# Routed rows of a feed-forward layer: which of gathers, scatters and plain transfers carries them, and when attention begins

## What was changed

The two passes of the first layer each get one new way for one of their two routed transfers.

- Pass 0, products: ScalarE's queue writes four tiles of products at a time, as they lie, to `y_slots`; after the last, GpSimd gathers them back by token, 16 gathers of 128 rows in four groups. The 23 scatters of this pass are gone.
- Pass 1, rows: GpSimd scatters the scaled rows by token to their slots in `x_slots` (cleared at the start), 16 scatters in turns 7 to 17, and the sync engine's queue then loads all 23 tiles in four plain pieces to `xs_1`. The 23 gathers of this pass are gone.
- Attention of sequence 0 begins when its first four token tiles are combined and normalised. The combines of groups 2 and 3 and the second normalise move in between its first halves of chunks. From NORMALISE_2 on every stage is at the slot of the plan that it had.
- The scatters of products of pass 1 begin at turn 32, two in a turn. The first combine of sequence 1 stands ahead of the second 46 turns. Rows are gathered 10 tiles ahead in pass 0 (6 before), from a ring of 12 tiles (8 before).

```diff
-RING = 8
-LEAD = 6
+RING = 12
+LEAD = (10, 0, 6, 6)
+SENT = (1,)
+WRITTEN = (0,)
+X_PIECES = (0, 3, 9, 16, NT)
+Y_PIECE = 4
...
+SEND_FROM, SEND_TURNS = 7, 11
+SPREAD_FROM = NT + 9
+FIRST_STEPS = ([COMBINE + 1, NORMALISE, FIRST_CHUNK, HALVES, HALVES + 1, COMBINE + 2, HALVES + 2, HALVES + 3,
+                COMBINE + 3, NORMALISE + 1] + list(range(HALVES + 4, STAGES)))
...
+    moved = {}
+    for i in range(PAIRS):
+        moved.setdefault((0, SEND_FROM + i * SEND_TURNS // PAIRS), []).append(("send", 1, i))
+    for g in range(GROUPS):
+        moved.setdefault((0, NT + 1 + 2 * g), []).append(("fetch_back", 0, g))
+    spread = 0
+    for i in range(NT + 2, RUN + 1):
+        upto = i - 1 if i < RUN else RUN
+        turn = [] if i < SPREAD_FROM else range(spread, min(spread + 2, upto - NT))
+        moved.setdefault((0, i), []).extend(("spread", NT + j) for j in turn)
+        spread += len(turn)
+    assert spread == NT
+    for i in range(2, RUN + 1):
+        moved.setdefault((1, i), []).append(("spread", RUN + i - 2))
+    moved[1, RUN].append(("spread", 2 * RUN - 1))
...
+    beside[NT + 4, 1] = [lambda: stages(0, COMBINE, COMBINE + 1)]
+    left = attention(0, FIRST_STEPS, beside, range(NT + 6, RUN + 1))
...
+    stages(1, COMBINE, COMBINE + AHEAD)
+    fetch(RUN + lead(RUN))
 
     beside = {}
-    attention(1, begun, beside, range(SECOND, NT))
+    left = attention(1, range(COMBINE + AHEAD, STAGES), beside, range(SECOND, NT))
+    assert not left
...
+            sp.wait_ge(S["slots_clear"], 1)
+            sp.dma_start(x_lanes, xs_1[:, :, :].rearrange("p t d -> p (t d)")).then_inc(S["slots_zero"], 16)
+            def load_slots():
+                sp.wait_ge(S["x_sent"], 16 * PAIRS)
+                for i, (j0, j1) in enumerate(zip(X_PIECES, X_PIECES[1:])):
+                    sp.dma_start(xs_1[:, j0:j1].rearrange("p t d -> p (t d)"),
+                                 x_lanes[:, j0 * D:j1 * D]).then_inc(x_slots_in[i], 16)
...
-            weights(0, at[0])
-            load_back(0)
-            weights(at[0], RUN)
+            weights(0, SEND_FROM + SEND_TURNS + W_RING)
+            load_slots()
+            weights(SEND_FROM + SEND_TURNS + W_RING, RUN)
             load_back(1)
...
+                    if s in SENT:
+                        continue
...
+            def send(s, i):
+                b = s % BATCH
+                t, k = divmod(i, TOPK)
+                if i == 0:
+                    g.wait_ge(S["slots_zero"], 16)
+                    g.wait_ge(S["slot_row_ok"], s + 1)
+                g.wait_ge(S["rows_ok"], PAIRS * s + i + 1)
+                at = k * TB + t
+                g.indirect_dma_start(x_slots, bass.IndirectOffsetOnAxis(ap=slot_row[:, b, at:at + 1], axis=0),
+                                     rows[:, b, t, k, :], None).then_inc(S["x_sent"], 16)
+            def fetch_back(s, i):
+                b = s % BATCH
+                if i == 0:
+                    g.wait_ge(S["y_written"], 16 * -(-NT // Y_PIECE))
+                for t in range(i * TG, (i + 1) * TG):
+                    for k in range(TOPK):
+                        at = k * TB + t
+                        g.indirect_dma_start(back[:, b, t, k, :], None, y_slots,
+                                             bass.IndirectOffsetOnAxis(ap=slot_row[:, b, at:at + 1], axis=0)
+                                             ).then_inc(y_fetched[i], 16)
...
-            def turn(r, i):
-                if i >= 2:
-                    spread_y(r * RUN + i - 2)
-                if i == RUN:
-                    spread_y(r * RUN + RUN - 1)
...
+                copied(h)
                 pe.wait_ge(xn_ok[b], norm * TB + (h + 1) * HALF)
+                if h == 1:
+                    wait_from(pe, S["qt_ok"], given["q_t"])
+                    wait_from(pe, S["attnt_ok"], given["attn_t"])
+                    wait_from(pe, S["own_x"], given["proj"])
...
+                if s in SENT:
+                    if j in X_PIECES:
+                        pe.wait_ge(x_slots_in[X_PIECES.index(j)], 16)
+                    rows_in = xs_1[:, j, :]
+                else:
+                    at = gathered(m)
+                    pe.wait_ge(xs_in[at % RING], 16 * (at // RING + 1))
+                    rows_in = xs[:, at % RING, :]
...
+                    if s in WRITTEN and (j == NT - 1 or (j % Y_PIECE == 0 and j > 0)):
+                        j0, j1 = ((j - Y_PIECE, j) if j < NT - 1 else (j - j % Y_PIECE, NT))
+                        act.wait_ge(S["ysb_ok"], s * NT + j1)
+                        act.dma_start(y_lanes[:, j0 * D:j1 * D],
+                                      y_sb[:, s % BATCH, j0:j1].rearrange("p t d -> p (t d)")).then_inc(S["y_written"], 16)
...
+                if s in SENT or s in WRITTEN:
+                    v.scalar_tensor_tensor(slot_row[:, s % BATCH, :], slot_lane[:, :], float(NT), slot_tile[:, :], ALU.mult,
+                                           ALU.add).then_inc(S["slot_row_ok"], 1)
...
-                dve.wait_ge(y_back[b][i], 16 * (s // BATCH + 1))
+                dve.wait_ge(*back_in(s, i))
```

More of the change, by code:

```diff
@@ L37 @@
 RUN = BATCH * NT
+RUNS = 4
 H, HD = 16, 8
@@ L107, in plan, with lead @@
     fetched, routed = 0, 0
+    def lead(n):
+        return LEAD[min(n // NT, RUNS - 1)]
     def fetch(upto):
@@ L134, in turns @@
                 step()
+            for step in moved.get((r, i), ()):
+                order.append(step)
             order.append(("up", r, i))
@@ L138, in turns, with attention @@
             order.append(("down", r, i))
-            fetch(min(r * RUN + i + LEAD + 1, (r + 1) * RUN))
-    def attention(b, k, beside, at):
+            n = r * RUN + i + 1
+            fetch(min(n + lead(n), (r + 1) * RUN))
+    def attention(b, steps, beside, at):
+        steps = list(steps)
         for i in at:
             for part in range(2):
-                if k < STAGES and (part == 0 or k != HALVES) and (part == 1 or k not in ALONE):
+                if steps and (part == 0 or steps[0] != HALVES) and (part == 1 or steps[0] not in ALONE):
+                    k = steps.pop(0)
                     beside[i, part] = [lambda k=k: stages(b, k, k + 1)]
-                    k += 1
-        return k
+        return steps
+    moved = {}
[13 more added lines that the diff above has]
+    moved[1, RUN].append(("spread", 2 * RUN - 1))
     for b in range(BATCH):
@@ L155, in plan @@
         route(s, step)
-    fetch(LEAD)
+    fetch(lead(0))
     beside = {(2 + k, 1): [lambda k=k: route(1, k)] for k in range(CHOOSE_B, PLACE_E + 1)}
-    k = attention(0, COMBINE, beside, range(NT + 1 + BACK, RUN + 1))
+    beside[NT + 4, 1] = [lambda: stages(0, COMBINE, COMBINE + 1)]
+    left = attention(0, FIRST_STEPS, beside, range(NT + 6, RUN + 1))
     turns(0, beside)
-    begun = COMBINE
-    while k < STAGES:
+    for k in left:
         stages(0, k, k + 1)
[L165 to L169, removed]
+    stages(1, COMBINE, COMBINE + AHEAD)
+    fetch(RUN + lead(RUN))
     beside = {}
-    attention(1, begun, beside, range(SECOND, NT))
+    left = attention(1, range(COMBINE + AHEAD, STAGES), beside, range(SECOND, NT))
+    assert not left
     for g in range(GROUPS):
@@ L207, in macaron @@
     rows_tok, y_tok = ([a[0:ROWS_ID].rearrange("(p r) d -> p (r d)", p=P) for a in scr] for scr in (rows_scr, y_scr))
+    x_slots, y_slots = (nc.dram_tensor(f"{n}_slots", [P * NT, D], F32).ap() for n in "xy")
+    x_lanes, y_lanes = (a.rearrange("(p r) d -> p (r d)", p=P) for a in (x_slots, y_slots))
     TW = TOPK * D
@@ L287, in macaron @@
         xs = sb("xs", [P, RING, D])
+        xs_1 = sb("xs_1", [P, NT, D])
+        slot_row = sb("slot_row", [P, BATCH, PAIRS], I32)
         silu = sb("silu", [P, 2, HC * P])
@@ L324, in macaron @@
             y_ok ysb_ok qkv_ok roped_ok v_ok qk_ok q_tr qt_ok kv_ok sums_mm
-            times_ok parts_mm past_ok added_ok state_ok attn_ok attn_tr attnt_ok proj_ok x_ok own_v own_x summed_ok out_st v_ones""".split()
+            times_ok parts_mm past_ok added_ok state_ok attn_ok attn_tr attnt_ok proj_ok x_ok own_v own_x summed_ok out_st v_ones
+            slots_clear slots_zero slot_row_ok x_sent y_written""".split()
         S = {n: sem(n) for n in names}
@@ L328, in macaron, with gathered, tile_at, back_in @@
         w_in = [sem(f"w_in{i}") for i in range(W_RING)]
+        x_slots_in = [sem(f"x_slots_in{i}") for i in range(len(X_PIECES) - 1)]
         x_in = [[sem(f"x_in{b}_{h}") for h in range(2)] for b in range(BATCH)]
         rows_out, y_out = ([sem(f"{n}{b}") for b in range(BATCH)] for n in ("rows_out", "y_out"))
-        stats_ok, aggr_ok, var_ok, rstd_ok, xn_ok, xnt_tr, xnt_ok = (
+        stats_ok, aggr_ok = ([[sem(f"{n}{b}_{norm}") for norm in range(3)] for b in range(BATCH)] for n in ("stats_ok", "aggr_ok"))
+        var_ok, rstd_ok, xn_ok, xnt_tr, xnt_ok = (
             [sem(f"{n}{b}") for b in range(BATCH)]
```

(72 more changed lines are left out.)

## The computation

```python
def layer(x):                                   # x: [2, 1024, 128] float32
    x = x + 0.5 * ffn(layernorm(x))
    x = x + attention(layernorm(x))
    x = x + 0.5 * ffn(layernorm(x))
    return x

def ffn(x):                                     # 2048 tokens, 8 experts, 2 per token
    scores = softmax(xf @ gate_w.T)
    _, sel = top_k(scores + expert_bias, 2)
    top_scores = take_along_axis(scores, sel, axis=1).reshape(-1)
    order = argsort(sel.reshape(-1), stable=True)
    token_idx = order // 2
    routed = xf[token_idx] * top_scores[order][:, None]
    # per expert e: h = silu(xe @ w1[e]) * (xe @ w3[e]); y = h @ w2[e]; w1, w3: 128x352
    return zeros_like(xf).at[token_idx].add(grouped_ffn(routed))

def attention(x):                               # 16 heads of 8, causal, linear
    Q, K = relu(rope(x @ wq)), relu(rope(x @ wk))
    kv_cumsum = cumsum(einsum('blhd,blhm->blhdm', K, v), axis=1)
    k_cumsum = cumsum(K, axis=1)
    out = einsum('blhd,blhdm->blhm', Q, kv_cumsum) / (einsum('blhd,blhd->blh', Q, k_cumsum)[..., None] + 1e-6)
    return out.reshape(b, l, 128) @ wo
```

## Baseline

| | |
|---|---|
| median of 3 runs | 403.74 us (400.63 to 404.3) |
| profiled execution, its time and span | 401.67 us, 399.8 us |
| TensorE, VectorE, ScalarE, GpSimd busy | 78%, 58%, 36%, 62% |
| gathers `xs<-rows_scr` on GpSimd | 92, 974 ns of engine each, 3.2 us to landing |
| scatters `y_scr<-y_sb` on GpSimd | 92, 996 ns each |
| `kv` on GpSimd | 16, 2186 ns each |
| weights `w_up` | 184 transfers of 176 KB |
| `hid` on VectorE | 92, 550 ns each |
| plain writes `rows_scr<-rows`, 512 KB each | 2.6 us to landing |

### Its profile

How to read it: one execution, slowest core, us unless ns; L and a number is a source line. 1 busy time by engine, 2 the same in 40 slices (tenths; PEclk the granted TensorE clock), 3 DMA queues, 4 the chain that set the end, 5 groups by cost and what they waited for, 6 DMA issues and landing times.

```text
span 399.8 us, 8178 instructions
## 1 busy us (share of the span) xinstructions
PE 310.6 (78%) x2249; PEld 278.7 (70%) x2249; DVE 231.3 (58%) x814; ACT 144.2 (36%) x427; POOL 248.2 (62%) x253
## 2 busy tenths in 40 slices
PE   0821999998956998987852779898877799899870
PEld 0821999998845877766841668777767699798870
DVE  3792386222272699997496629999856922432123
ACT  1250474444412232322570233222226644344330
POOL 1305577777784878785325558787855277777760
PEclk9999999999976899999995789999999999999896
DMA  8514688766671231223116713212234767977535
GB/s 227 107 65 149 199 245 264 232 204 196 199 253 57 65 92 57 85 66 97 52 66 214 226 52 101 87 57 75 75 106 125 222 179 216 283 220 214 155 110 164
DMA packets 44202, 58.53 MB, mean 146 GB/s; under 512 B 6776, under 2 KB 38016, under 8 KB 44160
## 3 DMA queue, kind: packets, MB, share of 16 engines
q1 hardware_dynamic: 37120, 41.75, 35.3%
q0 software_dynamic: 5888, 12.07, 10.0%
q10 hardware_dynamic: 1152, 4.19, 3.0%
HBM read 46.58 MB, written 11.40 MB: 145 GB/s over the span
## 4 chain that ended last, share of the span: by engine, by line
PE 41%; POOL 20%; DVE 15%; DMA 10%; issue 9%; ACT 4%; SPq 1%; ACTq 0%; POOLq 0%; DVEq 0%
PE bank L581 18%; PE bank L609 10%; POOL kv L467 8%; POOL y_scr L444 5%; POOL xs L436 5%; PE bank L641 5%; DMA xs<-rows_scr,row_from 5%; PE bank L528 2%; DMA y_scr<-y_sb,row_i 2%; PE bank L593 2%; DVE at_lane L984 2%; DMA back<-y_scr 2%; DVE hid L1010 1%; DVE xn L881 1%; PE bank L537 1%
## 5 line engine op out<-in xcount | busy, mean ns | idle before, releaser
L581 PE MATMUL bank<-xs_t,w_up 128*128 128x128 f32 x1104 | 150.5, 288 | 9.8 <-DVE hid L1010 5.7
L581 PEld LDWEIGHTS bank<-xs_t,w_up 128*128 128x128 f32 x1104 | 140.4, 202 | 17.5 <-DVE hid L1010 7.2
L436 POOL DMA_INDIRECT xs<-rows_scr,row_from x92 | 89.6, 974 | 51.2 <-issue 24.2
L444 POOL DMA_INDIRECT y_scr<-y_sb,row_i x92 | 91.6, 996 | 46.2 <-ACT y_sb L776 29.0
L1010 DVE TENSOR_TENSOR hid<-silu,bank 128x384 f32<-128x384 f32 x92 | 50.6, 550 | 94.8 <-PE bank L581 92.7
L609 PE MATMUL bank<-w_sb,hid 128*128 x552 | 80.7, 284 | 3.8 <-DVE hid L1010 1.7
L609 PEld LDWEIGHTS bank<-w_sb,hid 128*128 128x128 f32 x552 | 71.1, 196 | 6.2 <-issue 5.3
L764 ACT ACTIVATE silu<-bank 128x384 f32<-128x384 f32 x92 | 45.1, 490 | 59.1 <-PE bank L581 56.6
L641 PE MATMUL bank<-kv,consts_sb 128*128 128x288 f32 x128 | 38.7, 425 | 7.3 <-POOL kv L467 7.2
L772 ACT ACTIVATE xs_t<-bank 128x128 f32<-128x128 f32 x92 | 25.3, 275 | 51.7 <-PE bank L593 51.7
L593 PE MATMUL bank<-consts_sb,xs 128*128 128x128 f32 x92 | 26.9, 293 | 18.2 <-DMA xs<-rows_scr,row_from 18.2
(11 more groups left out here) (100 smaller groups left out, 300.4 us busy)
## 6 DMA issues: line engine op xcount, KB each, us to landing
w_up<-in_L_ffn_w_dram SPq DMA_DIRECT2D x184, 176.0 KB
rows_scr<-rows ACTq DMA_DIRECT2D x8, 512.0 KB, 2.6
back<-y_scr SPq DMA_DIRECT2D x16, 256.0 KB, 4.0
xs<-rows_scr,row_from POOLq DMA_INDIRECT x92, 3.2
y_scr<-y_sb,row_i POOLq DMA_INDIRECT x92
x_sb<-in_L_attn_x_dram SPq DMA_DIRECT2D x4, 256.0 KB, 3.9
w_sb<-in_L_ffn_w_dram SPq DMA_DIRECT2D x2, 512.0 KB, 6.7
out_dram<-x_sb SPq DMA_DIRECT2D x8, 128.0 KB
```

The costliest lines, as they stand in the source:

```text
L436: g.indirect_dma_start(xs[:, n % RING, :], None, rows_scr[b], bass.IndirectOffsetOnAxis(ap=row_from[:, b, j:j + 1], axis=0)).then_inc(xs_i ...
L444: g.indirect_dma_start(y_scr[b], bass.IndirectOffsetOnAxis(ap=row_i[:, b, j:j + 1], axis=0), y_sb[:, b, j, :], None).then_inc(y_out[b], 16)
L581: ins = pe.matmul(up_bank[:, c * P:(c + 1) * P], w_up[:, n % W_RING, w, c * P:(c + 1) * P], xs_t[:, n % XT_RING, :], start=True, stop=True)
```

## Expected

The prediction took VectorE to bound attention: 4 us gained, 6 and 2 lost, about 4 slower, against 2 to 3 us back from second attention and clock; 404.5 us, range 396 to 411.

## Timing with the edit

Slower: a run takes 5.1% more time than it did.

The changed kernel took 423.53 us (median of 4 runs, 421.82 to 425.07) against 403.38 us: ratio 1.051, 95% interval 1.0466 to 1.0554, 20.1 us slower. The profiled execution took 424.04 us with a span of 422.2 us; that of before had 399.8 us, so the two traces differ by 22.4 us.

The account below looks back on a forecast made before the run.

Parts of the forecast that it names:

- no change of over 1% the likeliest: Whole kernel: within 1% of before had chance 0.38, against 0.29 for faster and 0.33 for slower by over 1%.
- attention is bound by VectorE at about 6.84 us a chunk: First attention: VectorE, busy 19.00 of 20 us, sets the pace, so work moved in adds its time there.
- The first `kv` was to come 5.5 us earlier: Start of first attention: first `kv` near 123 us, 5.5 us earlier; the second only about 4 us earlier.
- The chain of the 16 gathers: Products of pass 0 back by token: 16 gathers, about 1.27 us each with issue, two groups landed by 112 us.
- That stall: Tile 22: its weights queue behind the slot load, which waits for 16 sends; some 2 us lost.
- A smaller dip of the clock: A smaller clock dip, together with the second attention half a turn earlier, gives back 2 to 3 us.
- GpSimd's backlog to be gained: Scatters of pass 0's last products: GpSimd's backlog of 8 us before attention goes away.
- What moves into attention: First attention: two combines (3.5 us), a normalise (1.3) and two `hid` (1.1) add together 6 us on VectorE.
- The second attention: Second sequence: attention half a turn earlier, together with a smaller clock dip, gives back 2 to 3 us.

## Looking back

### Why the prediction was wrong

The forecast was 404.5 us in a range of 396 to 411, with no change of over 1% the likeliest; the kernel took 423.5 us, 5.1% more than before.

**The main cause, which the forecast did not have.** Each chunk of attention (128 tokens, one `kv`, the keys times values that GpSimd makes) is planned in two halves, and each turn of the plan has two places for a half: ahead of a tile's up products, and between them and the down products. The new plan takes up a different number of places ahead of the second chunk, so from there to the end of the first attention each half stands on the other side. The second half of a chunk now runs ahead of a tile's down products with no up products between. Both write to one PSUM bank, and the kernel lets TensorE write down products only after VectorE has read the half's last products. TensorE waited 10.3 us for that in 8 waits (1.6 us in 2 before), VectorE then waited for TensorE's sums, and a chunk took 7.73 us instead of 6.84. An empty step that sets the halves back to their old sides, with everything else of the change kept, gave 406.97 us instead of 423.53; the same empty step put behind the halves gave 420.87. So the sides of the halves are worth some 14 us (13.9 by the medians; the second of these kernels is known to 1% either way): about 6 us from the fourth to the eighth `kv` (31.7 us with the new sides, 25.4 with the old) and the rest mostly in the turns right behind them, where the eighth `kv` and the root of the last norm of the sequence are 21.0 us apart instead of 15.4. In these turns stand two of the 8 waits for the bank, 2.2 us each.

The Trainium skill, "PSUM — Partial Sum Buffer", section "PSUM bank collisions raise a hardware error", says to guard PSUM with semaphores by bank and quadrant and not by address. By that rule the wait cannot simply be dropped, although the down products write other columns than VectorE reads; the waits of the trace agree with a guard by bank, and no run here shows what happens without it.

**The step that failed: attention is bound by VectorE at about 6.84 us a chunk, and what moves into it adds its busy time.** The chunk took 7.73 us, while VectorE was busy 15.00 of 20 us after 19.00 before: a busy share near the top did not mean that only VectorE's work set the pace. In the kernel before, TensorE also waited about 0.5 us in a chunk for `kv`, because GpSimd had a scatter (products of a tile to DRAM) and a gather (rows of a later tile) between the rope sum, which its `kv` needs, and `kv`. The change also moves the scatter ahead of the rope sum, which the forecast passed over as a matter of order. That move alone, in the kernel before, gave 395.93 us, some 8 us less, with chunks of 6.05 to 6.35 us in the first attention from the second on. In the changed kernel only the second attention had this gain (first to eighth `kv` 42.2 us instead of 48.9); in the first the swapped halves put the scatters, two in a turn, between rope sum and `kv` once more:

```profile
167.19 0.72 POOL L547 TENSOR_TENSOR roped<-by_cos,by_sin 128x256 f32<-128x256 f32 x1 [2.76 <-PE bank L752]
168.07 1.01 POOL L540 DMA_INDIRECT y_scr<-y_sb,row_i  x1 [0.15 <-issue]
169.38 0.95 POOL L540 DMA_INDIRECT y_scr<-y_sb,row_i  x1 [0.30 <-issue]
170.36 2.18 POOL L557 TENSOR_TENSOR kv<-qk,v 128x1152 f32<-128x1152 f32 x1
```

**The first `kv` was to come 5.5 us earlier and came 2.1 us later.** The chain of the 16 gathers that bring the products back was priced well: with six tiles of weights in flight instead of four, and the change otherwise whole, the first `kv` came at 123.91 us, where 123 had been forecast. The terms that failed stand ahead of it. The weights of tile 22 queue on the sync engine behind a wait for the 16 scatters of rows and behind the load of all slots. That stall was forecast at some 2 us, with the scatters done near 83 us, and measured 5.4 us: the last was issued at 84.17, the queue went on at 86.98 and came to the weights at 89.50. The up products behind it took 2.90 us instead of 1.50. A smaller dip of the clock had been forecast too, and it was deeper: the granted clock was 0.50 in 97 to 100 us (the level of 1.2 GHz) and 0.73 on the mean of 97 to 131 us (0.83 before). The time at which the products of tile 22 were ready was read one tile too early: 95.06 us is the copy of tile 21, the next at 97.69 is that of tile 22. So GpSimd's backlog to be gained was 5 us and not 8. The kernel with six tiles of weights took 417.31 us, 6.2 less: the stall passes to the end.

**What moves into attention (two combines, a normalise and two `hid`) was to add 6 us: right in kind, too small.** Second `kv` to fourth took 22.6 us where 13.7 had been before, 8.9 more. The second normalise in mid-attention is a chain and not a sum of busy times: VectorE's statistics, GpSimd's root at 153.45, normalise at 154.54, TensorE's transposes at 155.88 after 2.9 us of idle time, and then a granted clock of 0.57 in 156 to 160 us, near the level of 1.2 GHz. With the halves on their old sides it is no shorter (23.2 us, in the kernel with the early empty step), and with the old transports it is 21.4, so most of this price is that of starting on half of the tokens. It ate the early start: of two kernels with the new transports and the halves on old sides, that which starts on half of the tokens took 406.97 us and that with the old plan 402.84, though its first `kv` came 6.8 us earlier. The intervals of these two overlap a little, so the size of the difference is rough.

**The second attention was to give back 2 to 3 us together with the clock, by standing half a turn earlier, and the stages from the second layer's normalise on were to keep their places.** The second attention gave more than that, 6.7 us from its first to its eighth `kv`; the scatter's move alone, in the kernel before, gave 4.2 of it (44.7 us instead of 48.9). But the stages from the second layer's normalise on stand a whole turn earlier, so that a tile is left over when routing is done. GpSimd's last scatter waits for it (237.76 us) and holds the first gather of the next pass to 239.04, 5.2 us behind the rows' addresses (233.82); before it was 1.3 us. The changed kernel with these stages alone put a turn later took 420.87 us, 2.7 us less than 423.53, which is within the two kernels' scatter and so a weak reading.

**The sum.** By medians of the kernels, one step after the other: the scatter's place 7.9 us faster (395.93 against 403.86 in the same comparison); the transports 6.9 slower (402.84), about what the stall at tile 22 costs; the start on half of the tokens 4.1 slower (406.97); the swapped sides 13.9 slower (420.87); the later stages a turn earlier 2.7 slower (423.53). The first two cancel, which is why the kernel with the new transports and the scatter's move, but the old plan of the first attention, showed no difference. The steps depend on the order in which they are taken: the new plan of attention with the old transports, which has the scatter's move too, took 414.08 us, so there the transports cost 9.4.

What stays open: how much of the 13.9 us is the wait for the bank and how much the scatters, which the swapped sides put between rope sum and `kv` again. TensorE's idle time ahead of its sums is only 0.8 us in the changed kernel against 7.3 before, and the wait for the bank is 1.02 us in a chunk that is 1.39 us longer than the 6.34 of the kernel with the early empty step, which speaks for the bank; a kernel with the down products in another bank was not tried. The interval of the kernel with the moved scatter is 2.2% wide, so its gain is surely above 1% and its size is rough, and with it that of the transports' 6.9 us.

### What to carry to other kernels

When a plan interleaves two streams of work, a shift by an odd number of half steps changes every pair of neighbours in the rest of the loop. List for each engine which instruction now stands directly behind which, and ask which buffers or banks the two share; the busy share of the binding engine tells nothing of it. Ask of an engine that looks like the bound whether the others wait for something else within the same loop. Measure the parts of a bundled change apart: here a gain of 8 us and a loss of 7 hid each other, and the best of these kernels was the old one with one line moved. A transfer whose issue waits for another engine holds up all that its queue issues later, here weights that nobody had counted as part of the change.

### What the runs showed of the hardware

GpSimd issued back-to-back gathers and scatters of 128 rows of 512 B mostly every 1.25 to 1.29 us (0.94 to 1.00 busy, 0.30 between them), in both directions and for either kind of address list, so the 16 gathers of the products took 20 us of its time and their landing, 2.8 us at the median, came on top.

The clear of the slots, one plain write of 1472 KB, took 8.6 us to land near the start and was hardly felt: the first gather moved from 33.31 to 33.94 us. In the middle the sync engine's queue waited 4.0 us for the sends and was at the weights 2.5 us after it began to issue the slot load of the same size; the up products that need these weights started 7.0 us behind their issue (89.50 to 96.52), with the DMA engines busy at 0.81 on the mean of 84 to 97 us (0.68 before).

TensorE's granted clock was 0.50 of full speed in 97 to 100 us, after a stop of 5.4 us, and twelve up products took 2.90 us there where they took 1.50 at a granted clock of 1.00.
